# Feed-forward of a decoder layer: the last two blocks of up and of silu's magnitudes stay in SBUF, and silu is stored ahead of up

**Profiler page.** One profiled execution on the slowest core, in us unless ns is written; L12 is line 12 of the kernel. 1 busy time (PEld: TensorE's weight loads), 2 busy tenths in 40 slices (PEclk: granted clock), 3 DMA queues, 4 the chain that ended last, 5 costly groups with the idle time before them and its releaser, 6 DMA issues. The chain is left out here.

```text
span 3998.8 us, 88030 instructions
## 1 busy us (share of the span) xinstructions
PE 3616.1 (90%) x37584; PEld 2925.2 (73%) x37584; DVE 2635.5 (66%) x4569; ACT 1596.4 (40%) x1845; POOL 762.4 (19%) x598
## 2 busy tenths in 40 slices
PE   6999999999999699999986999999999940399999
PEld 5777777777777577777765888887888830288887
DVE  3777777776777537877776555555666657666666
ACT  3333333333332223333322333336888865433332
POOL 1333333332333101111110000002112200022222
PEclk9999999999999799999998999999999975699999
DMA  2111111111111302222213433336888789755552
GB/s 80 40 40 50 39 40 40 48 41 35 40 39 34 111 22 89 75 86 75 86 56 116 150 135 149 131 127 263 307 306 307 294 323 417 305 213 208 207 206 77
DMA packets 157336, 540.40 MB, mean 135 GB/s; under 512 B 22944, under 2 KB 22944, under 8 KB 128544
## 3 DMA queue, kind: packets, MB, share of 16 engines
q1 hardware_dynamic: 156960, 534.88, 36.3%
HBM read 325.11 MB, written 209.72 MB: 134 GB/s over the span
## 5 line engine op out<-in xcount | busy, mean ns | idle before, releaser
L1973 PE MATMUL dn_acc<-ffn_wd_hi,dn_o_hi 128*128 128x512 f32 x768 | 299.9, 390 | 54.5 <-DVE dn_o_lo L2002 54.5
L522 POOL TENSOR_SCALAR_AFFINE_SELECT a_p_t<-a_p_t 128x1024 f32<-128x1024 f32 x128 | 204.2, 1617 | 553.8 <-ACT a_p_t L448 553.8
L1368 PE MATMUL ga_acc<-ffn_xt_hi,ffn_wg_hi 128*128 128x512 f32 x768 | 308.4, 402 | 0.6 <-DVE ffn_wg_lo L1451 0.6
L1600 PE MATMUL up_acc<-ffn_xt_hi,ffn_wu_hi 128*128 128x512 f32 x768 | 300.1, 391 | 6.5 <-PEq L1265 6.5
L1368 PE MATMUL ga_acc<-ffn_xt_hi,ffn_wg_lo 128*128 128x512 f32 x768 | 302.3, 394 | 0.0
L1368 PE MATMUL ga_acc<-ffn_xt_lo,ffn_wg_hi 128*128 128x512 f32 x768 | 301.3, 392 | 0.0
L1600 PE MATMUL up_acc<-ffn_xt_lo,ffn_wu_hi 128*128 128x512 f32 x768 | 299.9, 391 | 0.0
L1600 PE MATMUL up_acc<-ffn_xt_hi,ffn_wu_lo 128*128 128x512 f32 x768 | 299.7, 390 | 0.0
L1973 PE MATMUL dn_acc<-ffn_wd_lo,dn_o_hi 128*128 128x512 f32 x768 | 299.7, 390 | 0.0
L1973 PE MATMUL dn_acc<-ffn_wd_hi,dn_o_lo 128*128 128x512 f32 x768 | 299.7, 390 | 0.0
L1473 DVE TENSOR_REDUCE ffn_gate_max<-ga_stage 128x1 f32<-128x512 f32 x192 | 131.5, 685 | 232.2 <-ACT ga_stage L1407 232.2
(11 more groups left out here) (265 smaller groups left out, 9349.3 us busy)
## 6 DMA issues: line engine op xcount, KB each, us to landing
gate<-ga_stage SPq DMA_DIRECT2D x48, 1024.0 KB, 3.9
up_g_in<-gate SPq DMA_DIRECT2D x48, 1024.0 KB, 8.0
up<-up_stage SPq DMA_DIRECT2D x48, 1024.0 KB, 3.9
ffn_u_in<-up SPq DMA_DIRECT2D x48, 1024.0 KB, 19.2
ffn_u_in<-up SPq DMA_DIRECT2D x14, 3072.0 KB, 10.5
silu<-up_h_int SPq DMA_DIRECT2D x48, 512.0 KB, 4.8
silu_abs<-up_h_abs SPq DMA_DIRECT2D x48, 512.0 KB, 6.2
pt_h_abs<-silu_abs SPq DMA_DIRECT2D x48, 512.0 KB, 19.8
```

The lines of the kernel that those rows point to most:

```text
L522: nc.gpsimd.affine_select(out=keys, in_=keys, compare_op=ALU.is_ge, fill=0.0, base=(1 - g) * S, pattern=[[0, HG * K], [1, S]], channel_mul ...
L1368: mm = nc.tensor.matmul(acc[:, n % 4, :], w[:, k, j * P:(j + 1) * P], x[:, k, :], start=(k == 0 and m == 0), stop=(k == K - 1 and m == 2))
L1600: mm = nc.tensor.matmul(acc[:, n % 8, :], w[:, k, j * P:(j + 1) * P], x[:, k, :], start=(k == 0 and m == 0), stop=(k == K - 1 and m == 2))
L1973: mm = nc.tensor.matmul(acc[:, n % 4, :], o[:, n % 2, j, :], w[:, j, :], start=(j == 0 and m == 0), stop=(j == J - 1 and m == 2))
```

**Starting point.**

| what | value |
|---|---|
| time, median of 3 (lowest to highest) | 3995.94 us (3995.45 to 4003.06) |
| profiled execution, its own time | 4000.47 us |
| profiled execution, span of the trace | 3998.8 us |
| busy over the span: TensorE / VectorE / ScalarE | 90% / 66% / 40% |
| VectorE in the product-maximum stage: product and maximum (L1878) | 109.9 us and 4.0 us for 48 groups |
| VectorE there: weights (L1845, L1849, L1851, L1855, L1859, L1864) | 8.2, 2.1, 3.0, 8.3, 8.3, 8.2 us |
| first product of that stage on VectorE begins | 3264.86 us |
| ScalarE there: weights (L1818) | 6.9 us |
| up stage: TensorE, 2300 to 3200 us | 893.49 us busy of 900 |
| median issue to landing: silu store, up store, gate load | 4.8, 3.9, 8.0 us |

**Computes.**

```python
def act_qdq(x):                      # 16 bit, one scale for the whole tensor
    scale = jnp.maximum(jnp.max(jnp.abs(x)) / qmax, 1e-12)
    return jnp.clip(jnp.round(x / scale), -qmax - 1.0, qmax) * scale
...
x = act_qdq(x)
up = act_qdq(x @ lpbq_dequant(w_up).T)
gate = act_qdq(x @ lpbq_dequant(w_gate).T)
sig = fixed_qdq_u16(jax.nn.sigmoid(gate))
gate = act_qdq(gate * sig)           # silu
o = act_qdq(gate * up)
return o @ lpbq_dequant(w_down).T
```

**Modification.** In the up stage the ring for up's tiles holds six groups instead of four and outlives the stage: it is now the same memory as `u_in`, which the product-maximum stage reads. The magnitudes of silu go to a ring of six groups that also outlives the stage. So after the up stage the groups of blocks 13 and 14 (the last two in its order) lie in SBUF. The product-maximum stage takes them first, then loads blocks 2 to 12 and 15 from HBM, and last blocks 0 and 1, whose magnitudes ScalarE makes from `h_in`, the signed silu that the down stage needs anyway. Magnitudes of blocks 0, 1, 13 and 14 are no longer written. To make room, `s_int` shares the memory of `h_int` (VectorE then waits until the silu store of two groups earlier has landed), and `xt_int` has one buffer instead of two. The silu store is issued ahead of the up store, and the magnitudes' store behind it. The down weights are loaded whole at the start of the product-maximum stage.

```diff
 def up_stage(...):
+    R = 2 * NG
     ORDER = [NBLK - 1, *range(NBLK - 1)]
+    ABS_STORED = [i for i in range(N - R) if ORDER[i // NG] >= 2]
...
+        def stage(i, j):
+            return u_ring[i // NG % 2][:, 4 * (i % NG) + j, :]
+        s_int = h_int[:, :, :].bitcast(U16)
...
             def load_x(b):
-                if b >= 3:
-                    sp.wait_ge(lo_done, b - 2)
-                sp.dma_start(xt_int[:, b % 2, :, :], xt_kept[ORDER[b]]).then_inc(x_loaded[b % 2], 16)
+                if b >= 2:
+                    sp.wait_ge(lo_done, b - 1)
+                sp.dma_start(xt_int[:, :, :], xt_kept[ORDER[b]]).then_inc(x_loaded[b % 2], 16)
...
             for i in range(N):
-                if i % NG == 1 and 3 <= i // NG + 2 < NBLK:
-                    load_x(i // NG + 2)
                 if i >= 1 and i + 1 < N:
                     load_g(i + 1)
+                if i >= 2:
+                    store_h(i - 2)
                 if i >= 1:
                     store_u(i - 1)
                 if i >= 2:
-                    store_h(i - 2)
+                    store_abs(i - 2)
+                if i % NG == 2 and i // NG + 2 < NBLK:
+                    load_x(i // NG + 2)
             store_h(N - 2)
             store_h(N - 1)
+            store_abs(N - 2)
+            store_abs(N - 1)
             store_u(N - 1)
...
-                    if j == 0 and i >= 4:
-                        act.wait_ge(u_stored[i % 4], i // 4 * 16)
+                    if j == 0 and i >= R:
+                        act.wait_ge(u_stored[i % R], i // R * 16)
...
-                    if j == 0:
+                    if j == 1:
                         dve.wait_ge(sig_done, i + 1)
+                        if i >= 2:
+                            dve.wait_ge(h_stored[i % 2], i // 2 * 16)
                         nc.vector.tensor_scalar(s_int[:, i % 2, :], sig[:, i % 2, :], SIG_ONE, SIG_ONE - 1.0, ALU.mult, ALU.min).then_inc(s_rounded, 1)
...
 def product_top_stage(...):
-    ORDER = [*range(2, NBLK), 0, 1]
+    ORDER = [NBLK - 3, NBLK - 2, *range(2, NBLK - 3), NBLK - 1, 0, 1]
...
-            for i in range(N):
-                if i >= R:
-                    sp.wait_ge(u_ready, i - R + 1)
+            def load_w(r):
+                sp.dma_start(w_in[:, r * C:(r + 1) * C, :], w_down[r].rearrange("p (c d) -> p c d", c=C)).then_inc(w_loaded[r], 16)
+
+            load_w(0)
+            for u in range(2):
+                sp.dma_start(h_in[u][:, :, :], silu[u]).then_inc(h_kept[u], 16)
+            for r in range(1, w_down.shape[0]):
+                load_w(r)
+            for i in range(R, N):
+                sp.wait_ge(u_ready, i - R + 1)
+                sp.dma_start(slot(u_in, i), group(up, i)).then_inc(u_loaded[i % R], 16)
+                if i < N - R:
                     sp.wait_ge(topped, i - R + 1)
-                sp.dma_start(slot(u_in, i), group(up, i)).then_inc(u_loaded[i % R], 16)
-                sp.dma_start(h_abs[:, i % R, :].rearrange("p (j t) -> p j t", j=4), group(silu_abs, i)).then_inc(h_loaded[i % R], 16)
-                if i in (N // 3, 2 * N // 3):
-                    u = i // (N // 3) - 1
-                    sp.dma_start(h_in[u][:, :, :], silu[u]).then_inc(h_kept[u], 16)
-                if i % 3 == 0 and i // 3 < W:
-                    load_w(i // 3)
+                    sp.dma_start(h_abs[:, i % R, :].rearrange("p (j t) -> p j t", j=4), group(silu_abs, i)).then_inc(h_loaded[i % R], 16)
...
+            def absolute(i):
+                u = i // NG - (NBLK - 2)
+                if i % NG == 0:
+                    act.wait_ge(h_kept[u], 16)
+                act.wait_ge(topped, i - R + 1)
+                nc.scalar.activation(h_abs[:, i % R, :].rearrange("p (j t) -> p j t", j=4), h_in[u][:, 4 * (i % NG):4 * (i % NG) + 4, :],
+                                     ACT.Abs).then_inc(h_ready, 1)
+
             act.wait_ge(us_done, 3)
             for i in range(N):
-                act.wait_ge(u_loaded[i % R], i // R * 16 + 16)
+                if i >= R:
+                    act.wait_ge(u_loaded[i % R], i // R * 16)
                 if i >= 2:
                     act.wait_ge(topped, i - 1)
                 nc.scalar.activation(wide(u_abs, i), slot(u_in, i), ACT.Abs, scale=ms[:, 3:4]).then_inc(u_ready, 1)
+                if N - R <= i + 1 < N:
+                    absolute(i + 1)
                 if i % 3 == 2 and i >= 5 and i // 3 - 1 < W:
                     high(i // 3 - 1)
...
-                dve.wait_ge(h_loaded[i % R], i // R * 16 + 16)
+                if i >= N - R:
+                    dve.wait_ge(h_ready, i - (N - R) + 1)
+                elif i >= R:
+                    dve.wait_ge(h_loaded[i % R], i // R * 16)
```

More of the change, by code:

```diff
@@ L1481, in _, with up_stage @@
                         low_w(J + b - 1)
-def up_stage(nc, gate, xt_kept, up, silu, silu_abs, wu_hi, wu_lo, xt_hi, xt_lo, xs, ms, gate_top, gate_max, silu_top, up_top, NBLK):
+def up_stage(nc, gate, xt_kept, up, silu, silu_abs, u_ring, h_ring, wu_hi, wu_lo, xt_hi, xt_lo, xs, ms, gate_top, gate_max, silu_top, up_top, NBLK):
     K = D // P
@@ L1498, in sem @@
             return nc.alloc_semaphore("up_" + name)
-        xt_int = sb("xt_int", [P, 2, K, TB], I16)
-        stage = sb("stage", [P, 4, 4, TB])
+        xt_int = sb("xt_int", [P, K, TB], I16)
         g_in, sig = sb("g_in", [P, 2, F]), sb("sig", [P, 2, F])
-        g_int, s_int, h_int = sb("g_int", [P, 2, F], I16), sb("s_int", [P, 2, F], U16), sb("h_int", [P, 2, F], I16)
-        h_abs = sb("h_abs", [P, 2, F], I16)
-        part, total = sb("part", [P, 3]), sb("total", [P, 3])
+        g_int, h_int = sb("g_int", [P, 2, F], I16), sb("h_int", [P, 2, F], I16)
+        s_int = h_int[:, :, :].bitcast(U16)
+        sums = sb("sums", [P, 6])
+        part, total = sums[:, 0:3], sums[:, 3:6]
         peak_g, peak_s = sb("peak_g", [P, 1], I16), sb("peak_s", [P, 1], U16)
-        peak_sig, peak, below = sb("peak_sig", [P, 1]), sb("peak", [P, 1]), sb("below", [P, 1], I32)
+        peaks, below = sb("peaks", [P, 2]), sb("below", [P, 1], I32)
+        peak_sig, peak = peaks[:, 0:1], peaks[:, 1:2]
         acc = ctx.enter_context(nc.psum_tensor("up_acc", [P, 8, TB], F32))
@@ L1514, in up_stage @@
         h_stored = [sem(f"h_stored{u}") for u in range(2)]
-        a_stored = [sem(f"a_stored{u}") for u in range(2)]
+        a_stored = [sem(f"a_stored{s}") for s in range(R)]
         abs_done = sem("abs_done")
-        u_stored = [sem(f"u_stored{s}") for s in range(4)]
+        u_stored = [sem(f"u_stored{s}") for s in range(R)]
         reduced, everywhere, gs_done, hs_done = sem("reduced"), sem("everywhere"), sem("gs_done"), sem("hs_done")
@@ L1548, in store_h, with store_abs @@
                 sp.dma_start(group(silu, i), flat(h_int, i)).then_inc(h_stored[i % 2], 16)
-                sp.wait_ge(abs_done, i + 1)
-                sp.dma_start(group(silu_abs, i), flat(h_abs, i)).then_inc(a_stored[i % 2], 16)
+            def store_abs(i):
+                if i in ABS_STORED:
+                    sp.wait_ge(abs_done, i + 1)
+                    sp.dma_start(group(silu_abs, i), h_ring[:, i % R, :].rearrange("p (j t) -> p j t", j=4)).then_inc(a_stored[i % R], 16)
             def store_u(i):
                 sp.wait_ge(topped, 4 * i + 4)
-                sp.dma_start(group(up, i), stage[:, i % 4, :, :]).then_inc(u_stored[i % 4], 16)
+                sp.dma_start(group(up, i), u_ring[i // NG % 2][:, 4 * (i % NG):4 * (i % NG) + 4, :]).then_inc(u_stored[i % R], 16)
             load_x(1)
-            load_x(2)
             sp.wait_ge(below_done, 1)
@@ L1585, in _ @@
                 sp.wait_ge(h_stored[u], 16 * N // 2)
-                sp.wait_ge(a_stored[u], 16 * N // 2)
-            for s in range(4):
-                sp.wait_ge(u_stored[s], 16 * N // 4)
+            for s in range(R):
+                sp.wait_ge(a_stored[s], 16 * sum(i % R == s for i in ABS_STORED))
+                sp.wait_ge(u_stored[s], 16 * N // R)
         @block.tensor
@@ L1609, in high @@
                     act.wait_ge(products, (b - 1) * J)
-                nc.scalar.activation(xt_hi[1 - b % 2][:, :, :], xt_int[:, b % 2, :, :], ACT.Copy).then_inc(hi_done, 1)
+                nc.scalar.activation(xt_hi[1 - b % 2][:, :, :], xt_int[:, :, :], ACT.Copy).then_inc(hi_done, 1)
             def sigmoid(i):
@@ L1622, in round_h @@
                     act.wait_ge(hs_done, 3)
-                if i >= 2:
-                    act.wait_ge(h_stored[i % 2], i // 2 * 16)
                 nc.scalar.activation(h_int[:, i % 2, :], sig[:, i % 2, :], ACT.Copy, scale=ms[:, 2:3]).then_inc(h_rounded, 1)
             def absolute(i):
-                if i >= 2:
-                    act.wait_ge(a_stored[i % 2], i // 2 * 16)
-                nc.scalar.activation(h_abs[:, i % 2, :], sig[:, i % 2, :], ACT.Abs, scale=ms[:, 2:3]).then_inc(abs_done, 1)
+                stored = sum(n % R == i % R for n in ABS_STORED if n < i)
+                if stored:
```

(61 more changed lines are left out.)

**Outcome.** Change in run time: -0.68%.

The changed kernel takes 3975.86 us (median of 6 runs, 3967.75 to 3979.1). The kernel before, in as many runs beside it, takes 4000.52 us. The ratio is 0.9932, with a 95% interval of 0.9919 to 0.9946: about 27 us less, between 22 and 32; the two medians differ by 24.7 us.

The account below looks back on a forecast made before the run. The product-maximum stage was taken as bound by its loads, then by ScalarE in the last six groups. From group 41, 2 + 24 + 2.3 us end it near 3434 instead of 3455.9, 22 us earlier: 3974 us, 3966 to 3983.

Parts of the forecast that it names:

- the last six groups: Product-maximum stage after group 41: ScalarE also makes magnitudes, 4 us a group where up's load alone takes 2.5; 24 us.
- loads that the product-maximum stage no longer makes: Product-maximum stage: 12 loads of magnitudes and six of up leave the queues, 12.6 MB or 30 us, not all arriving.
- a head start alone: Product-maximum stage, follow-up rival: gain is six groups at hand when up's scale comes; 6.3 MB put back changes nothing, 190 us.
- drain: End of the up stage: without the last magnitudes' stores, the last store of up is issued about 2 us earlier.
- VectorE close behind: Product-maximum stage to group 41: VectorE needs 138 us, till 3401 us, loads until about 3403; 2 us added.
- The way to the other side: Up stage: VectorE's silu-store wait delays ScalarE and TensorE, 1 us in each of 46 groups, about 4020 us; slower 0.03.

**Why the prediction was right.**

The forecast was 3974 us, 22 us less than the 3995.94 us then known for the kernel before. Measured were 3975.86 us, and 4000.52 us for the kernel before in as many runs beside it. The mechanism held. That the two times lie within 2 us is in part luck: the kernel before took 4.6 us more than the forecast started from, and the gain was about 3 us larger than forecast (24.7 us by these medians, 25.1 us in the part that the change touches). Of these 3 us 1.8 lie in the last six groups, the rest in rounding and in the arrival of the loads, as told below.

**The main cause: loads that the product-maximum stage no longer makes.** That stage is bound by its DMA queues, which move 416 GB/s without a break before and after the change. The change takes 18 loads, 12.6 MB, off them, worth 30 us. From the last evacuation of the up stage to the last product it went from 215.3 to 190.2 us, 25.1 us less, and the whole kernel from 4000.52 to 3975.86 us. That it is the bytes was tried in two places: 6.3 MB of loads put back in the middle of the stage, which nobody waits for, cost 14.7 us, and the kept up loaded again at the start, also 6.3 MB, cost 15.2 us; 6.29 MB at 416 GB/s are 15.1. In the first of these everything that the change keeps was still at hand at the start, so a head start alone is not what was gained. The Trainium skill (HBM Reference, section Specifications (TRN2)) says that a core that streams alone comes to about 425 GB/s where its share of the memory is about 358. The trace's 416 GB/s lies near the first and well above the second.

**What ate the rest of the 30 us.** The prediction took the last six groups to be bound by ScalarE, which rounds up there and makes the magnitudes of blocks 0 and 1 besides: 4 us a group where the load takes 2.5. Measured were 3.69 and 2.49 us, so that six groups took 1.8 us less than forecast. With the six passes left out, and VectorE reading the signed silu in their place, the stretch fell from 190.2 to 184.4 us: the passes cost 5.8 us. One small term was missing. In the kernel before, the magnitudes of the last group are the last load of the stage, and the last product does not wait for them but for ScalarE's rounding of up; so this load, 0.52 MB or 1.3 us at 416 GB/s, had cost nothing, and taking it off earned nothing. The 30.2 us of loads (12.58 MB at 416 GB/s), less 1.3, less 5.8, with 1.9 us of drain, are 25.0; 25.1 were measured. The 1.3 us are worked out from the order of the loads and were not tried by themselves. Seen from the other side, with those magnitudes stored and loaded again as before, the stretch took 190.7 us, so that half of the magnitudes' saving (3.15 MB, 7.6 us of the queues) bought 0.5 us. The rest of the change, 9.4 MB or 22.7 us at 416 GB/s, is nearly the whole of the gain in the stage: with the drain's 1.9 us it makes 24.6, which is what 190.7 us lies below 215.3. The new order of the stores and the weights' move to the start of the stage were not undone by themselves; this sum leaves at most some tenths of a us for them.

**VectorE close behind.** The prediction gave VectorE until 3401 us for group 41, the last whose magnitudes are loaded, and the loads until 3403, and added 2 us for their meeting. In the changed kernel's trace VectorE sets the pace for about the first 45 us, since six groups are in hand, and from about 3310 us on ScalarE waits for every load again up to group 41. Group 41's rounding starts 141.5 us after VectorE's first product of the stage (3408.99 and 3267.50 us); the prediction came to 142 (3405 less about 3263), or 140 without the 2 us. So the size held, but no run shows whether VectorE had a part in it.

**The drain.** The end of the up stage, from the last evacuation to the start of the next stage, was put at 2 us shorter; it is 1.9 us (4.9 instead of 6.8 us from the last evacuation to the issue of the last store of up), which no longer stands behind a store of magnitudes.

**The way to the other side did not open.** VectorE's new wait for the silu store adds 12.8 us in five pieces over the up stage. TensorE's matmuls there span about 524 us from the first start to the last with and without it, and ScalarE shows no wait for VectorE there. How much slack is left was not measured.

**What to carry to other kernels.**

Where a stretch is bound by DMA queues that run at their full rate, a change is worth its bytes over that rate, as far as someone waits for what comes behind them: 6.3 MB cost 15 us in the middle of this stretch and at its start alike, while the last 0.5 MB, with nothing behind them, seem to have cost nothing. Having six groups at hand early did not keep the gain once the bytes were put back. And count only up to the point at which another engine's period per step meets the new period of the loads: here two passes of ScalarE, 3.69 us, stood in for a load of 3.77, and that part of the saving came to nothing. Work that replaces a load should go to the engine, or to the time, that has idle room: ScalarE waited 43 us for loads earlier in this stage, and had no room to spare in the six groups where the passes were put (a ring that lets them run earlier was not tried).

**What was not expected of the hardware.**

The last evacuation of the up stage starts between 3237.96 and 3246.97 us in the six traces. The difference arises ahead of the change, in stages whose code is the same in all kernels: the first matmul of the gate stage is already displaced, from 2127.4 us (first six groups of up loaded again) to 2137.7 us (magnitude passes left out). The mean granted clock of TensorE between 1800 and 2190 us differs too, 0.93 of full speed before the change (gate stage from 2129.9 us on) and 0.89 with the magnitude passes left out, a mean between the two levels of 1.2 and 2.4 GHz; but with 6.3 MB put back on the queues it was 0.93 and the gate stage came at 2135.0 us, so the clock of that stretch alone doesn't explain it, and the cause stays open. The spread is as large as a third of the effect, and it is why the stretch in the trace tells the experiments apart where the medians can't: the passes left out are 5.8 us by the trace, while the intervals of the two ratios, 0.9932 and 0.9927, overlap.
